# GpSimd computes the token differences of the feed-forward mixing

**Trace summary.** One profiled execution on the slowest core, in us unless ns is written; L12 is line 12 of the kernel. 1 busy time (PEld: TensorE's weight loads), 2 busy tenths in 40 slices (PEclk: granted clock), 3 DMA queues, 4 the chain that ended last, 5 costly groups with the idle time before them and its releaser, 6 DMA issues.

```text
span 728.1 us, 15852 instructions; the slowest of 8 cores (723.4 to 728.1 us)
## 1 busy us (share of the span) xinstructions
PE 616.1 (85%) x4680; PEld 326.2 (45%) x4680; DVE 560.3 (77%) x1143; ACT 537.6 (74%) x1060; POOL 207.5 (28%) x184
## 2 busy tenths in 40 slices
PE   1978799989989999989899999955997896896993
PEld 0434445545555545555555555523543442442441
DVE  3563788998998988989888988899559759759234
ACT  2135779888988988998888898856884784693773
POOL 3561032143143144134134313401013403303213
PEclk9999999999999999999999999985999999999998
DMA  7999889978998999989998876898824244313304
GB/s 171 180 185 156 146 152 178 174 148 163 168 152 153 164 156 183 172 157 181 154 164 162 151 159 133 157 249 190 234 94 187 67 145 145 112 63 116 116 1 173
DMA packets 202738, 111.21 MB, mean 153 GB/s; under 512 B 181408, under 2 KB 184736, under 8 KB 202272
## 3 DMA queue, kind: packets, MB, share of 16 engines
q1 hardware_dynamic: 197536, 95.52, 61.7%
q0 software_dynamic: 5120, 14.68, 13.5%
HBM read 62.99 MB, written 23.59 MB: 119 GB/s over the span
## 4 chain that ended last, share of the span: by engine, by line
PE 50%; DVE 18%; DVEq 10%; issue 10%; ACT 5%; POOL 2%; DMA 2%; ACTq 1%; SPq 0%; POOLq 0%
PE PS L520 19%; PE PS L583 6%; PE PS L674 6%; PE PS L715 5%; PE PS L703 4%; DVEq L834 4%; PE PS L604 3%; DVE sneg L764 3%; PE PS L513 3%; PE PS L533 3%; DVE tmpAB L745 2%; DVE tmpAB L742 2%; DVEq L814 2%; ACT Pn L935 2%; POOL kqnat L1096 2%
## 5 line engine op out<-in xcount | busy, mean ns | idle before, releaser
L764 DVE CUSTOM_DVE_ANT_0 sneg<-PS,mqs 128x640 f32<-128x640 f32 (+1 forms) x272 | 215.8, 813 | 51.5 <-PE PS L583 43.5
L935 ACT ACTIVATE Pn<-sneg,nm 128x640 bf16<-128x640 f32 (+1 forms) x272 | 221.2, 814 | 37.7 <-DVE nm L764 36.1
L520 PE MATMUL PS<-wbig,xll 128*128 128x512 bf16 x768 | 181.0, 379 | 6.4 <-DVE tmpAB L745 4.1
L583 PE MATMUL PS<-kT,qEO 128*128 128x128 bf16 (+3 forms) x656 | 113.5, 279 | 23.1 <-DVE nm L764 22.9
L1096 POOL TENSOR_TENSOR kqnat<-tmpAB 128x512 bf16<-128x512 f32 x74 | 94.4, 1278 | 114.0 <-DVE tmpAB L745 114.0
L520 PEld LDWEIGHTS PS<-wbig,xll 128*128 128x128 bf16 x768 | 69.4, 97 | 82.9 <-issue 11.8
L583 PEld LDWEIGHTS PS<-kT,qEO 128*128 128x128 bf16 x656 | 53.9, 98 | 65.6 <-issue 36.1
L1101 POOL TENSOR_SCALAR st<-st 128x1 f32<-128x1 f32 x17 | 4.5, 266 | 246.2 <-ACT st L919 246.2
L674 PE MATMUL PS<-wout_b,oTs 128*128 128x512 bf16 x272 | 64.2, 378 | 1.6 <-DVE sneg L832 1.0
L604 PE MATMUL PS<-v_nat,PT 128*128 128x64 bf16 x1344 | 62.4, 194 | 3.6 <-DMA PT<-Pn 2.5
L917 ACT ACTIVATE st<-st,sb_consts 128x1 f32<-128x1 f32 x70 | 20.4, 291 | 56.4 <-DVE st L890 22.8
(11 more groups left out here) (92 smaller groups left out, 932.6 us busy)
## 6 DMA issues: line engine op xcount, KB each, us to landing
xb<-x_ext SPq DMA_DIRECT2D x20, 512.0 KB, 4.9
x2spill<-xb SPq DMA_DIRECT2D x17, 512.0 KB, 3.0
wbig<-wqkv POOLq DMA_DIRECT2D x12, 512.0 KB, 21.4
wbig<-wff SPq DMA_DIRECT2D x12, 512.0 KB, 5.2
kT<-x2spill SPq DMA_DIRECT2D x9, 512.0 KB, 5.5
out<-kT SPq DMA_DIRECT2D x9, 512.0 KB, 3.0
tmpAB<-x2spill SPq DMA_DIRECT2D x8, 512.0 KB, 5.6
v_nat<-x2spill SPq DMA_DIRECT2D x7, 512.0 KB, 5.5
```

Source lines behind the costliest of these rows:

```text
L520: last = pe.matmul(PSf[:, col:col + 512], xlt_part(t, c * 128, 128), wslice(base, c, lo, 512), start=(c == 0), stop=(c == 7))
L583: last = pe.matmul(PSf[:, col:col + nb * 128], qq[:, qc:qc + 128], kT[:, kc:kc + nb * 128], start=True, stop=True)
L764: ve.tensor_tensor_reduce(out=sneg[:, dst + lo:dst + 640], in0=PSf[:, col + lo:col + 640], in1=mqs[:, mcol + lo:mcol + 640], scale=-0.125, ...
L935: sc.activation(Pn[:, dst + lo:dst + 640], sneg[:, src + lo:src + 640], AF.Exp, bias=nm[:, hc:hc + 1], scale=-1.0, accum_out=rs[:, hc:hc + ...
```

**Old kernel.**

| what | us |
|---|---|
| median of 3 runs | 730.37 (729.66 to 730.95) |
| the profiled execution, its own time | 729.59 |
| its span on the slowest core | 728.1 |
| TensorE matmuls busy in the span | 616.1 (85%) |
| VectorE busy | 560.3 (77%) |
| ScalarE busy | 537.6 (74%) |
| GpSimd busy | 207.5 (28%) |

**Reference program.**

```python
x_prev = jnp.concatenate([jnp.zeros((B, 1, C), x.dtype), x[:, :-1, :]], axis=1)
xr = mu_r * x + (1.0 - mu_r) * x_prev
xk = mu_k * x + (1.0 - mu_k) * x_prev
r = jax.nn.sigmoid(jnp.einsum('btc,dc->btd', xr, W_r))
k = jnp.einsum('btc,dc->btd', xk, W_k)
k_act = jnp.square(jax.nn.relu(k))
out = r * jnp.einsum('btc,dc->btd', k_act, W_v)
...
x = x + _layernorm(_L0_attn_ref(_layernorm(x)))
x = x + _layernorm(_L0_ffn_ref(_layernorm(x)))
```

**Patch.** The difference of a chunk is made by GpSimd (`difference`), written to the place where the receptance input will stand, and signalled by a new semaphore `dif`. VectorE reads it there, writes the keys input, and then overwrites it with the receptance input. The copy of the last token of the supertile before (one column per chunk) and the waits for the buffers go to GpSimd too. The scratch tile of two halves and VectorE's drain behind the difference are gone. The differences of the first supertile are at slots 191 to 296, those of the others four slots ahead of their mixing; several other slots move by one to four.

```diff
@@ -45,23 +45,23 @@
 
 MM_SLOT = {"x": -2, "k0": 1, "k1": 2, "q0": 3, "kt": 5, "q1": 6, "v0": 8, "qt": 9, "v1": 11, "ot": 40,
            "w0": 44, "w1": 47}
-STEP_SLOT = {"xload": -19, "tabload": -25, "stats1": -8, "rstd1": -7, "norm1": -6, "stats2a": 46,
-             "stats2b": 48, "rstd2": 48, "nb2": 48, "apply2": 51, "add2": 52, "spill": 54}
+STEP_SLOT = {"xload": -17, "tabload": -21, "stats1": -8, "rstd1": -7, "norm1": -6, "stats2a": 46,
+             "stats2b": 48, "rstd2": 48, "nb2": 49, "apply2": 51, "add2": 52, "spill": 54}
 HEAD_SLOT = {
     0: {"xload": -30, "tabload": -27, "stats1": -14, "rstd1": -11, "norm1": -11, "x": -9,
-        "kt": 33, "v0": 64, "v1": 64},
-    1: {"xload": -29, "tabload": -18, "stats1": -13, "rstd1": -9, "norm1": -9, "x": -5,
+        "kt": 32, "v0": 62, "v1": 64},
+    1: {"xload": -29, "tabload": -19, "stats1": -12, "rstd1": -9, "norm1": -9, "x": -5,
         "kt": 34, "v0": 65, "v1": 65},
-    2: {"xload": -24, "tabload": -25, "stats1": -10, "rstd1": -8, "norm1": -3, "x": -3,
+    2: {"xload": -23, "tabload": -26, "stats1": -10, "rstd1": -8, "norm1": -3, "x": -3,
         "kt": 36, "v0": 66, "v1": 66},
-    3: {"xload": -22, "tabload": -22, "stats1": -8, "rstd1": -5, "norm1": 1, "x": 3,
-        "k0": 31, "k1": 32, "kt": 40, "qt": 44, "v0": 67, "v1": 68},
-    4: {"xload": -16, "tabload": 36, "stats1": 30, "rstd1": 30, "norm1": 33, "x": 38,
+    3: {"xload": -22, "tabload": -21, "stats1": -8, "rstd1": -5, "norm1": 0, "x": 0,
+        "k0": 31, "k1": 35, "kt": 40, "qt": 45, "v0": 67, "v1": 68},
+    4: {"xload": -16, "tabload": 34, "stats1": 30, "rstd1": 30, "norm1": 33, "x": 38,
         "k0": 41, "k1": 42, "kt": 56, "q0": 45, "q1": 46, "qt": 58},
 }
 
 
-KG = 28
+KG = 27
 QG = 37
 V0_SLOT = {"0": 59, "1": 60, "2": 62, "3": 64}
 S_OFF = 12
@@ -77,20 +77,24 @@
          [("fr", 0), ("fr", 1), ("fr", 2), ("fr", 3), ("fv", 0), ("fv", 1), ("fr", 4), ("fr", 5),
           ("fv", 2), ("fv", 3), ("fr", 6), ("fr", 7), ("fv", 4), ("fv", 5), ("fv", 6), ("fv", 7)])
 EARLY_SLOT = {"stats3": 54, "rstd3": 56, "norm3": 58, "tx": 60}
-MASK_OFF = 0
+MASK_OFF = -3
 PREP = 23
 ITEM_STEP = 2
 ITEM_SLOT = {"ld": -6, "stats3": -1, "rstd3": -1, "norm3": 1, "tx": 3}
-MIX0 = 315
+MIX0 = 316
 MIX0_STEP = 1
-MIX_LEAD = 10
+MIX_LEAD = 9
+
+DIF0 = 191
+DIF_STEP = 15
+DIF_LEAD = 4
 OUT_LAG = {"ff": 2, "rstd4": 2, "nb4": 2, "t2": 3, "ob": 3, "store": 7, "res": 0}
 WF_SLOT = {"wfk": 303, "wfr": 310, "wfv": 321}
 WF_STEP = 6
 
-CAST0 = 79
+CAST0 = 80
 CAST_STEP = 8
-FULL_SLOT = 332
+FULL_SLOT = 333
 
 SPLIT = 640
 HEAD_END = 59
@@ -125,6 +129,8 @@
         table[("mix", MIX0 + MIX0_STEP * c)] = c
         for sup in range(1, 4):
             table[("mix", F_OFF + 24 * sup - MIX_LEAD + c)] = 8 * sup + c
+            table[("dif", F_OFF + 24 * sup - MIX_LEAD + c - DIF_LEAD)] = 8 * sup + c
+        table[("dif", DIF0 + DIF_STEP * c)] = c
     for sup in range(4):
         for i, (kind, j) in enumerate(UNITS):
             n = F_OFF + 24 * sup + i
@@ -310,7 +316,6 @@
             tmpB = tmpAB[:, 1024:2048]
             knat = kqnat[:, 0:1024]
             qnat = kqnat[:, 1024:2048]
-            dch = xl2a
             qE = qEO[:, 0:2048]
             qO = qEO[:, 2048:4096]
 
@@ -800,24 +805,36 @@
                         ve.wait_ge(S["av"], NQ * 8)
                         for pr in range(NQ * 8 - PR, NQ * 8):
                             ve.wait_ge(ptsem(pr), 16 * (pr // PR + 1))
+                    if sup >= 2:
+                        ve.wait_ge(S["mm"], mm_no("fr", (sup - 2) * 8 + 7))
+                d = xr_half[sup % 2][:, c * 512:(c + 1) * 512]
+                xp = bass.AP(x2T, cur + c * 520 + 7, [[8320, 128], [1, 512]])
+                ve.wait_ge(S["dif"], u + 1)
+                ve.scalar_tensor_tensor(xk_half[sup % 2][:, c * 512:(c + 1) * 512], d, mus[:, 8 + c:9 + c], xp,
+                                        ALU.mult, ALU.add)
+                last = ve.scalar_tensor_tensor(d, d, mus[:, c:c + 1], xp, ALU.mult, ALU.add)
+                if c == 7:
+                    last.then_inc(S["mix"], 1)
+
+            def difference(gp, u):
+
+                sup, c = divmod(u, 8)
+                cur = (sup % 2) * 4160
+                if c == 0:
+                    gp.wait_ge(empty_sem("tx", 4 + 4 * sup), empty_cnt("tx", 4 + 4 * sup))
+                    if sup == 1:
+                        gp.wait_ge(S["av"], NQ * 8)
                     if sup >= 1:
                         prv = ((sup - 1) % 2) * 4160
-                        ve.tensor_copy(bass.AP(x2T, cur + 7, [[8320, 128], [520, 8], [1, 1]]),
+                        gp.tensor_copy(bass.AP(x2T, cur + 7, [[8320, 128], [520, 8], [1, 1]]),
                                        bass.AP(x2T, prv + 519, [[8320, 128], [520, 8], [1, 1]]))
-                        ve.drain()
+                        gp.drain()
                     if sup >= 2:
-                        ve.wait_ge(S["mm"], mm_no("fr", (sup - 2) * 8 + 7))
-                d = dch[:, (c % 2) * 512:(c % 2) * 512 + 512]
-                x = bass.AP(x2T, cur + c * 520 + 8, [[8320, 128], [1, 512]])
-                xp = bass.AP(x2T, cur + c * 520 + 7, [[8320, 128], [1, 512]])
-                ve.tensor_tensor(d, x, xp, ALU.subtract)
-                ve.drain()
-                ve.scalar_tensor_tensor(xk_half[sup % 2][:, c * 512:(c + 1) * 512], d, mus[:, 8 + c:9 + c], xp,
-                                        ALU.mult, ALU.add)
-                last = ve.scalar_tensor_tensor(xr_half[sup % 2][:, c * 512:(c + 1) * 512], d, mus[:, c:c + 1], xp,
-                                               ALU.mult, ALU.add)
-                if c == 7:
-                    last.then_inc(S["mix"], 1)
+                        gp.wait_ge(S["mm"], mm_no("fr", (sup - 2) * 8 + 7))
+                gp.tensor_tensor(xr_half[sup % 2][:, c * 512:(c + 1) * 512],
+                                 bass.AP(x2T, cur + c * 520 + 8, [[8320, 128], [1, 512]]),
+                                 bass.AP(x2T, cur + c * 520 + 7, [[8320, 128], [1, 512]]),
+                                 ALU.subtract).then_inc(S["dif"], 1)
 
             def ff_out(ve, u):
                 g, h = divmod(u, 2)
@@ -1100,6 +1117,9 @@
                         gp.wait_ge(S["rstd2"], t - QT0 + 1)
                         gp.tensor_scalar(stat(st2, t, 15, 1), stat(st2, t, 12, 1), stat(st2, t, 14, 1), -1.0,
                                          ALU.mult, ALU.mult).then_inc(S["nb2"], 1)
+                    u = tile_at(n, "dif")
+                    if u is not None:
+                        difference(gp, u)
                     t = tile_at(n, "add2")
                     if t is not None:
                         gp.wait_ge(S["t1n"], t - QT0 + 1)
```

**After the run.** The kernel now needs 1.1% less time.

The changed kernel took 722.75 us (median of 4 runs, 722.34 to 723.50), the kernel before 730.66 us (729.66 to 734.16) on the same chip. The ratio is 0.9889 with a 95% interval of 0.9868 to 0.9909: the change makes the kernel about 8 us faster. Some executions, whatever the kernel, show a lower granted clock on part of the cores and take longer; they are left out of every median in this document.

A forecast was written before the change was run, and what follows sets the result against it. The prediction took VectorE's mixing to set the time where the change acts. Three supertiles at 2 us plus 3 us for the first, 9 us, less 1 us for rope sums, gave 722.4 us, range 716.5 to 729.0.

The forecast's parts named there:

- 8 x 0.49 = 3.9 us: VectorE's mixing, each supertile: difference and drain leave VectorE, 0.49 us for each of eight chunks, 3.9 us gained before GpSimd's cost.
- forecast of 2 us: Each of the three later supertiles: 3.9 us taken from VectorE less 1.9 us held by GpSimd, 2 us gained.
- The end of attention: First supertile, mixed in attention's last slots: 3 us gained, since its differences lie far ahead.
- rope sums: Sums that now queue behind differences: 1 us taken off the gain.
- where GpSimd's differences fall: Mixing: four or five differences fit into VectorE's 6.86 us wait for the value product, about three fall among the mixing.
- The price of one held instruction: Mixing: about three differences hold VectorE for most of 3 x 1.27 = 3.8 us, half felt, 1.9 us a supertile.
- The second supertile: Mixing of the second supertile: 3.9 - 1.9 = 2 us gained, as in the third and fourth.
- The way to a slower kernel: GpSimd starts late, all eight differences hold the mixing: 19 us more, about 749 us; chance of slower by over 0.2% 0.10.

**Why the prediction was right, and where its steps failed.**

**The main cause.** VectorE no longer makes the differences and no longer drains behind them, and VectorE's mixing is what TensorE waits for. A chunk had cost VectorE 1.83 us and now costs 1.33 us where GpSimd leaves it alone. With nearly all of GpSimd's work taken out of the three later supertiles, and VectorE's share still taken away, the kernel took 708.07 us. Its yardstick, the kernel before with the same stand-in (the transposes of attention's probabilities replaced by copies of equal size), took 728.60: 20.5 us are the gross gain, the new slots included. GpSimd's full work gives 14.8 us of it back, mostly because it holds the mixing: the changed kernel with the stand-in took 722.84 us. So 5.8 us are left in that pair, and 7.9 us in the real one. The new slots alone, with VectorE making every difference, brought nothing: 732.2 us in the one run that there is, where the kernel before took 732.11 on that chip.

**What is left of it in a later supertile.** (An interval here and below is the time from one supertile's first keys product to the next one's; it holds the mixing of the later supertile.) In the third and fourth supertile of the changed kernel, on each of four cores read, the differences hold five mixing instructions, in one case six, for 3.84 to 4.06 us in all. That is what the change had taken away there, 8 x 0.49 = 3.9 us. By this count the two cancel, and the net gain has another source, which the prediction did not have: before, GpSimd's residual sums held two mixing instructions for 4.0 us (one of 2.84 us and one of 2.67, where 0.75 is the length alone), and after only for 1.8 us (1.47 and 1.86), since the first such sum now lies over an output that isn't held. With the new slots but VectorE still making these differences, such sums held it for 3.9 us, so this comes with the moved work and not with the slots. VectorE's mixing, from its first to its last instruction, went from 23.2 to 20.9 us in the third supertile, and its interval from 55.0 to 52.6. The prediction did not count on it: its forecast of 2 us there came out by luck.

**The end of attention: right in kind, a little small.** The prediction gave the first supertile 3 us, since its differences lie far ahead of their mixing, and took off 1 us for rope sums queued behind them. The first keys product of that supertile came 3.9 us earlier in the real pair and 2.5 us in the pair with the stand-in, on the mean of eight cores. With the new slots alone it came at 504.0 us, with the slots and these differences on GpSimd at 499.7: the moved work did it. No loss by rope sums shows in these numbers. Moving these eight differences alone, with the new slots, took the kernel from 728.60 to 726.31 us.

**The step that failed: where GpSimd's differences fall.** The prediction let four or five of a supertile's differences run in the 6.86 us in which VectorE waits for a value product. None did. TensorE had transposed the last tokens at 584.83 us, but their copy, which the differences wait for, started at 590.97 us in ScalarE's queue, and the first difference at 592.54, 1.77 us before the first mixing instruction at 594.31. So six or seven of the eight fell among the mixing, where three were forecast. The question that was left out was when the last input arrives, rather than when VectorE is free. The slot is 13 ahead of the keys product, and the copy's 14, but ScalarE was behind its own slots.

**The price of one held instruction was mis-sized the other way.** The prediction charged the whole difference, 1.27 us, for about three of them, and half of that as felt: 1.9 us a supertile. Taking turns, a pair takes 1.45 us where the mixing instruction alone takes 0.67 from one start to the next, so a difference costs 0.78 us, and five of the eight hit a mixing instruction: 3.9 us a supertile. With GpSimd's sums cut to one column, the intervals that hold the third and fourth supertiles' mixing shortened by 3.1 and 3.6 us. So it costs nearly twice the 1.9 us. But the gain before this cost was larger too: 5.5 us in the third supertile (55.0 to 49.5 us) where the count of 8 x 0.49 gave 3.9. Of the rest, 1.8 us are the residual sums, which hold VectorE for 2.2 us in that kernel and for 4.0 in the one before. The net was 2.4 and 2.3 us, near the forecast 2, but by two errors that cancel.

**The second supertile: the sign was wrong.** The forecast was 2 us of gain; it lost 1.8 us. GpSimd stood for 3.73 us after its first copy of last tokens, then made one difference, then an attention residual of 2.36 us lay before the next ones, and VectorE's first mixing instruction, which had waited 1.57 us for that difference, took 2.77 us. With the second supertile's differences and copy back on VectorE its interval returned to 58.2 us, but the pause moved to the third, whose interval grew from 52.6 to 56.3. So 3.7 us of the give-back are a cost paid once, wherever GpSimd's first drain behind work stands. Without it the second supertile would have gained about 2 us as well (1.8 - 3.7, an estimate from these two differences).

**What made the sum right.** The three later supertiles together gave 2.4 + 2.3 - 1.8 = 2.9 us, not 6. Attention gave 3.9, not 3 less 1. And from the fourth keys start to the end of the span the kernel is 1.5 us shorter, which the prediction did not have. On the mean of eight cores the work itself has nearly the same length there, from the keys start to the start of GpSimd's last sum: 49.2 us before and 48.9 after. What differs lies behind that sum, 6.2 us before and 4.9 after, and it is the other side of the second supertile's pause. Each program ends with a drain of every engine. GpSimd's closing drain took 4.66 us in the kernel before, where it was GpSimd's first one behind any work, and 1.36 us in the changed kernel, which had paid at its first copy. So the cost of the first drain moved from the end, where it showed as 1.3 us, into the second supertile, where it showed as 3.7. The three errors cancel: 8.3 us on the mean of the cores, where 8 were forecast. That the number came out so close is luck.

**The way to a slower kernel** that the prediction named, GpSimd starting late and holding the mixing, did occur for the most part: six or seven of eight differences fell among the third supertile's mixing. It did not cost the feared 19 us, since where the two engines took turns VectorE lost 0.78 us a turn and not the whole 1.27, only five of eight differences held a mixing instruction, and outputs that read PSUM were not held: they took 0.68 us with GpSimd's work over them.

**What to carry to other kernels.**

Work moved to GpSimd is cheap for VectorE only while VectorE does nothing, or works from PSUM. So ask first when its last input is written, and only then whether VectorE is idle at that moment. Read the price of a collision per turn, by laying the two timelines over each other, instead of charging one engine's whole instruction to the other. Count the collisions that were there before as well as the new ones: here GpSimd's old sums held VectorE for 2.2 us less in a supertile, by count the whole net gain of the third and fourth. And when part of a change loses, move that part away and read the next stage and the end of the program as well: here a cost that is paid once, with the first drain, simply moved along.

**What the runs showed that was not expected.**

GpSimd's first drain took 3.58 us, the two later ones 0.28 us. The source line of the changed kernel (DRAIN: duration ns min/median/max):

```profile
L831 POOLq DRAIN  x3: 284/284/3579, 533.3 to 643.2; - x3
```

The pause followed a copy of 8 elements per partition each time; it was there with sums of one column as well (3.74 us), and it moved from the second supertile to the third when the second's copy was taken away. The copy does not own it. In the kernel before, GpSimd makes no copy at all, and its first drain behind work is the one that closes the program, over the last sum of 1.27 us. The first line is of the kernel before, the second of the changed one, both on core 0:

```profile
L1127 POOLq DRAIN  x1: 4656/4656/4656, 717.5 to 717.5; - x1
L1147 POOLq DRAIN  x1: 1361/1361/1361, 716.0 to 716.0; - x1
```

The difference is 3.30 us, and so is 3.58 less 0.28. It is the same in every kernel of this document: 4.66 us where GpSimd had not drained behind work before, 1.36 us where it had, on the four cores of each that were read. The drains at the start of the program, before GpSimd has computed anything, take 0.03 to 0.19 us and don't pay it in advance. Why a first drain costs this was not tried. A drain early on GpSimd, where it waits anyway, might take 3.7 us out of the second supertile; that is a guess from these rows, and no run has it. The Trainium skill, GPSIMD Engine Reference, section "Instruction dispatch", says that the first call of a freshly loaded GpSimd routine pays a load of about 6 us without an instruction in the profile. Here the measured extra is 3.30 us, it stands in the drain's own record, and no run shows that code was loaded.

VectorE and GpSimd alternated while both had a queue of work: three mixing instructions of 1.52 us in a row in the third supertile, one for each difference, where alone a mixing instruction takes 0.75 us and a difference 1.05.
